# An adaptive layer-norm block on 8 cores: the attention residual leaves TensorE for GpSimd and ScalarE, and the bias rows become full products

## The chip, the cores and the metric

The kernel runs on the 8 cores of one Trainium2 chip. The 32 batch elements are split evenly, so every core works through 4 of them, with all the weights and without any exchange. The metric is the device time in microseconds of the slowest core.

## The reference, cut to what matters

```python
mod = (silu(c) @ wmod).reshape(32, 6, 1, 256)          # sa, ca, ga, sb, cb, gb: one row of 256 each per batch
h = layernorm(x) * (1 + ca) + sa                        # x: 32 x 512 x 256
# attention block, 16 heads of 16, linear attention:
q = (h @ Wq + bq) @ Wq2 + bq2;  k = (h @ Wk + bk) @ Wk2 + bk2;  v = (h @ Wv + bv) @ Wv2 + bv2
q = elu(q) + 1;  k = elu(k) + 1
S = k^T q  (per head);  out = (v S) / (sum(q * k) + 1e-6)
y = h + out @ Wo + bo                                   # the attention residual: h, not x
x = x + ga * (gamma * (y - mean(y)) * rsqrt(var(y) + 1e-3) + beta)
# feed-forward block with blockwise FP4 rounding of inputs, hidden values and weights:
h = layernorm(x) * (1 + cb) + sb
hid = silu(fp4(h) @ fp4(Wgate)^T) * (fp4(h) @ fp4(Wup)^T)      # 704 wide
x = x + gb * (fp4(hid) @ fp4(Wdown)^T)
```

## The kernel before, in words

A core takes its batches one after the other. A batch of 512 rows is four row tiles of 128 rows (index `t`, pairs `pair` of two tiles). Each step of the program is a small function, and `ORDER` lists by hand, for each engine, in which order the steps run: `name:batch:tile`. The order is fixed, so an instruction whose semaphore has not come holds up all that stands behind it on its engine. The steps of a batch are these.

- `norm` (ScalarE) writes the normalised rows `xn`. `turn_h` transposes them on TensorE into two PSUM banks, `tr_bank` (banks 0 and 1); ScalarE and VectorE scale them by `1 + ca` and split them into a high and a low part, `hT_hi` and `hT_lo`, both of the type float32r. `sa` is folded into bias rows.
- `project_qk` makes queries and keys of a row tile with six products of 512 columns. The bias row is a product of a selector `sel` and a table `rows`. Tiles 0 and 1 go to `qk_bank` (banks 2 and 3), tiles 2 and 3 to banks 0 and 1. `e_qk` (ScalarE, an exponential), `f_qk` (VectorE), `qk_prod` (GpSimd), `sum_heads`, `guard_qk`, `invert_qk` (VectorE) and `spread_r` (ScalarE, the tile `r_sp`) lead to the reciprocals, which `turn_r` transposes. `states`, `fold_v` and `attend` make the attention output `oT_f`.
- `project_o` multiplies it by `wo`. Into the same bank go the bias row and the residual: `hT_hi` and `hT_lo` are transposed back by products with a float32r identity, `identr`. This is `y`, in `qk_bank`.
- `y_stats`, `y_means`, `y_join`, `y_gain` and `y_add` are the layer norm of `y` and the gated sum `x1` (VectorE, with a small step on ScalarE and a power on GpSimd); `spread_g` and `spread_ln` spread rows of gains over the partitions; `modulate` on ScalarE and GpSimd makes the input of the feed-forward block.
- The feed-forward block goes by row tile: `turn_tail` transposes, `gate_up` (two halves of 12 products of 352 columns), `h_max` to `h_grid` on VectorE, `h_fit` and `h_fill` on GpSimd, `turn_hidden`, `down`, and `residual` on VectorE. It lags the attention by about a batch, and its steps stand in `ORDER` between those of the next batches. `w_max` to `w_turn` round and transpose the feed-forward weights during batches 0 and 1. In batch 0 TensorE has no feed-forward work, and `idle` issues small products instead.

The bias products use half of the array's rows each: `sel` and `rows` are stored twice, on partitions 0 to 63 and, by `side_rows`, on 64 to 127, and `half(n)` picks one. For the batches after the first, `bias_qk` opens two banks with a pair of such halves.

```python
def half(n):
    return slice(n * SIDE, (n + 1) * SIDE)      # SIDE = 64
...
for k in range(KC):                             # project_o, per row tile
    for part in hT:
        pe.matmul(y[:, k * P:(k + 1) * P], part[:, k, tile], identr[:], start=False, stop=False, ...)
for n in range(KC):
    last = pe.matmul(y, oT_f[:, n, tile], wo[:, n], start=False, stop=n == KC - 1, ...)
```

## Time and profile before

| | us |
|---|---|
| median of 3 runs | 252.9 (251.94 to 254.03) |
| the profiled execution's own time | 252.15 |
| its span, slowest core (7) | 250.4 |
| spans of the other cores | 247.8 to 250.4 |
| granted TensorE clock, mean of core 7 | 0.980 |

The span runs from the first to the last instruction of a core; 1.75 us of the profiled execution's time lie outside it. Busy times of TensorE are sums in which neighbouring products overlap, so the distance between two starts tells more of what a product takes than its own duration does. In the groups a name like `PE bank L1253` is an engine, the tile written, and a line of the program.

### The profile page before, as it was taken

Reading aid. Unit: us, or ns where it says so; the run is one execution under the profiler, and the core shown is the slowest. Engines: PE = TensorE matmul, PEld = TensorE weight load, DVE = VectorE, ACT = ScalarE, POOL = GpSimd, SP = SyncE. Lnnn points to the kernel's source line nnn. Section 1 sums busy time; section 2 is a strip of 40 time slices with the busy share of each in tenths; the row PEclk is TensorE's granted clock in tenths of the full one; section 3 lists DMA queues with packets and bytes.
Section 4 is the critical chain, followed back from the end, with each engine's and each line's share of the span. In section 5 each row is a group of like instructions: output and inputs, shape, how many; then the busy total and the mean of one; then the engine's idle time right before and its main releaser. Section 6 shows DMA issues by size and latency. Waiting matters only on the chain. (4 is left out here: it accounts for less than half of the span.)

```text
span 250.4 us, 5070 instructions; the slowest of 8 cores (247.8 to 250.4 us)
## 1 busy us (share of the span) xinstructions
PE 236.2 (94%) x1686; PEld 201.5 (80%) x1686; DVE 202.0 (81%) x453; ACT 136.0 (54%) x267; POOL 156.5 (62%) x181
## 2 busy tenths in 40 slices
PE   7697999999989999999999999999998899999984
PEld 7683468878678887889889888899897799889973
DVE  0377889999957999789998989788898888885871
ACT  2126356665686777966467683564437365425331
POOL 7417156858885848975962775474848866562360
PEclk9687999999999999999999999999999999999999
DMA  5998000200002000002000002000000010002002
GB/s 113 305 307 297 1 0 4 84 5 0 3 0 84 4 0 0 3 3 86 0 3 0 1 0 88 3 0 1 3 0 1 31 55 0 0 0 86 3 1 86
DMA packets 3491, 10.40 MB, mean 42 GB/s; under 512 B 644, under 2 KB 900, under 8 KB 3208
## 3 DMA queue, kind: packets, MB, share of 16 engines
q1 hardware_dynamic: 3464, 10.06, 12.7%
q8 instruction: 14, 0.23, 0.4%
q14 instruction: 13, 0.11, 0.1%
HBM read 7.96 MB, written 2.10 MB: 40 GB/s over the span
## 5 line engine op out<-in xcount | busy, mean ns | idle before, releaser
L1253 PE MATMUL bank<-wgu_hi,tailT_hi 128*128 128x352 f32 x128 | 43.9, 343 | 0.8 <-ACT tailT_hi L844 0.7
L645 POOL TENSOR_TENSOR hq<-hq_t,hq_ds 128x704 f32<-128x704 f32 (+1 forms) x17 | 23.3, 1375 | 30.1 <-DVE hq_t L1223 30.1
L1253 PE MATMUL bank<-wgu_lo,tailT_hi 128*128 128x352 f32 x128 | 41.2, 322 | 0.0
L1253 PE MATMUL bank<-wgu_hi,tailT_lo 128*128 128x352 f32 x128 | 41.2, 322 | 0.0
L1582 PE MATMUL bank<-wdn,hqT 128*128 128x256 f32 x128 | 30.2, 379 | 0.0
L852 ACT ACTIVATE sg<-bank 128x352 f32<-128x352 f32 x32 | 14.8, 464 | 24.9 <-PE bank L1253 24.7
L636 POOL TENSOR_TENSOR hq_v<-hh,hq_r 128x704 f32<-128x704 f32 (+1 forms) x17 | 22.3, 1317 | 7.0 <-DVE hq_r L1209 6.9
L1582 PEld LDWEIGHTS bank<-wdn,hqT 128*128 128x128 f32 x128 | 23.7, 190 | 2.8
L1253 PEld LDWEIGHTS bank<-wgu_hi,tailT_hi 128*128 128x128 f32 x128 | 24.0, 188 | 2.1 <-ACT tailT_hi L844 1.0
L1253 PEld LDWEIGHTS bank<-wgu_lo,tailT_hi 128*128 128x128 f32 x128 | 24.0, 188 | 0.4
L1253 PEld LDWEIGHTS bank<-wgu_hi,tailT_lo 128*128 128x128 f32 x128 | 24.0, 188 | 0.0
L1184 DVE TENSOR_TENSOR hh<-sg,bank 128x352 f32<-128x352 f32 x32 | 16.6, 517 | 7.7 <-PE bank L1253 3.0
L1582 PE MATMUL bank<-wdn,tailH 128*128 128x256 f32 x64 | 16.8, 385 | 2.2 <-DVE y_out L1234 2.1
L1504 PE MATMUL bank<-wo,oT_f 128*128 128x256 f32 x64 | 17.2, 392 | 0.0
L1216 DVE SCALAR_TENSOR_TENSOR hq_t<-hq_a,hq_v 128x704 f32<-128x704 f32 (+1 forms) x17 | 15.0, 890 | 1.6 <-ACT hq_a L859 1.5
L859 ACT ACTIVATE hq_a<-hq_v 128x704 f32<-128x704 f32 (+1 forms) x17 | 12.9, 759 | 6.0 <-POOL hq_v L636 5.9
L757 ACT ACTIVATE e_qk<-bank,neg_one 128x512 f32<-128x512 f32 x16 | 11.0, 690 | 9.1 <-PE bank L1433 4.8
L865 ACT ACTIVATE hqT<-bank 128x512 f32<-128x512 f32 x16 | 9.6, 597 | 11.7 <-PE bank L1569 11.6
L840 ACT ACTIVATE tailH<-bank 128x256 f32<-128x256 f32 x16 | 6.1, 381 | 16.9 <-PE bank L1540 14.0
L600 POOL TENSOR_TENSOR qk_prod<-f_qk 128x256 f32<-128x256 f32 x16 | 11.7, 743 | 5.1 <-DVE qks L1029 3.6
L1582 PEld LDWEIGHTS bank<-wdn,tailH 128*128 128x128 f32 x64 | 11.4, 189 | 4.3 <-ACT tailH L840 2.1
L1192 DVE TENSOR_REDUCE hq_m<-hh 128x44 f32<-128x704 f32 (+1 forms) x17 | 14.3, 840 | 0.4
(194 smaller groups left out, 648.3 us busy)
## 6 DMA issues: line engine op xcount, KB each, us to landing
x_in<-in_x SPq DMA_DIRECT2D x4, 512.0 KB, 3.5
...
```

The source lines that it names most:

```text
L600: pool.tensor_tensor(qk_prod[:, t % 2], f_qk[:, t, 0:D], f_qk[:, t, D:], ALU.mult).then_inc(S["prod_ready"], 1)
L636: pool.tensor_tensor(blocks(hq_v[:, t % 2, c]), blocks(hh[:, t % 2, c]), spread(hq_r[:, t % 2, g]), ALU.mult).then_inc(S["hq_v_ready"], 1)
L645: pool.tensor_tensor(blocks(hq[:, t % 2, c]), blocks(hq_g[:, c]), spread(hq_ds[:, t % 2, g]), ALU.mult).then_inc(S["hq_ready"], 1)
L757: act.activation(e_qk[:, t % 2], qk_banks[t][:], ACT.Exp, bias=neg_one[:]).then_inc(S["e_ready"], 1)
L852: act.activation(sg[:, h], g_bank[:, 0:HALF], ACT.Silu).then_inc(S["sg_ready"], 1)
L859: act.activation(hq_a[:, c], hq_v[:, t % 2, c], ACT.Abs, scale=ROUND_K).then_inc(S["hq_a_ready"], 1)
L1184: dve.tensor_tensor(hh[:, t % 2, h * HALF:(h + 1) * HALF], sg[:, h], u_bank[:, 0:HALF], ALU.mult).then_inc(S["hh_ready"], 1)
L1192: dve.tensor_reduce(out=hq_m[:, g], in_=blocks(hh[:, t % 2, c]), axis=AX.X, op=ALU.max, apply_absolute_value=True).then_inc(S["hq_m_ready" ...
L1216: dve.scalar_tensor_tensor(hq_t[:, c], hq_a[:, c], ROUND_MIN, hq_v[:, t % 2, c], ALU.max, ALU.subtract).then_inc(S["hq_t_ready"], 1)
L1253: last = pe.matmul(out_, a, w, start=n == 0, stop=n == len(pairs) - 1)
L1504: last = pe.matmul(y, oT_f[:, n, tile], wo[:, n], start=False, stop=n == KC - 1, skip_group_check=True)
L1582: last = pe.matmul(d_bank[:, 0:D], a, wdn[:, j], start=j == DH, stop=j == DH - 1)
```

## The change

1. The residual leaves TensorE. After the transposes of a batch have read `xn`, GpSimd multiplies it in place by `1 + ca`, spread over the partitions (`scale_x`, four operations of 128 x 256 per batch). ScalarE copies the result into the PSUM banks in which the output projection accumulates (the new ScalarE step `residual`, two operations of 128 x 512 per batch). The 64 `identr` products of the kernel are gone.
2. `y` moves from banks 2 and 3 to banks 0 and 1 (`y_bank`), which are also the banks of the transposes. So `turn_h` of the next batch waits until `x1` of this one is complete. `spread_ln` moves to banks 2 and 3.
3. The bias products use all 128 partitions and one copy of the rows; `half`, `side_rows` and `bias_qk` are gone. Each row tile gets a bias product of its own in `project_qk` (512 columns) and in `project_o` (256 columns).
4. `1 + ca` becomes one more row of the table, with one more product per batch (256 columns) and one more copy on ScalarE, `ca_bc`. The two operations that split the rows are 1792 elements wide instead of 1536.
5. `r_sp` has a tile of its own and no longer shares one with `xn`.
6. All four orders are new. Where rows are numbered below, the number is the place on the engine.

On TensorE, batch 1, the output projection opens like this before (`bank` is any PSUM bank, `rows` and `sel` the bias rows and their selector, `[waits ...]` the semaphores waited on):

```order
224 L1494 MATMUL bank<-rows,sel 128x512 [waits o_ready,rows_side_ready,wvs_lo_ready,bvs_ready]
225 L1494 MATMUL bank<-rows,sel 128x512
226 L1501 MATMUL bank<-identr,hT_hi 128x128
227 L1501 MATMUL bank<-identr,hT_lo 128x128
228 L1501 MATMUL bank<-identr,hT_hi 128x128
229 L1501 MATMUL bank<-identr,hT_lo 128x128
230 L1504 MATMUL bank<-wo,oT_f 128x256 x2
```

and like this after:

```order
198 L1499 MATMUL bank<-rows,sel 128x256 [waits y_in_ready,o_ready]
199 L1501 MATMUL bank<-wo,oT_f 128x256 x2
200 L1499 MATMUL bank<-rows,sel 128x256 [waits y_in_ready]
201 L1501 MATMUL bank<-wo,oT_f 128x256 x2
202 L1270 MATMUL bank<-wgu_hi,tailT_hi 128x352 [waits sg_ready,tail_lo_ready,tail_hi_ready]
```

Per row tile the four `identr` products make way for one 256-column bias product; the two 64-row openers are gone, and `y_in_ready` (the write by ScalarE) is a new wait. A half of `gate_up:0:0` now stands between the two pairs of row tiles.

On TensorE, batch 1 to 2, the last product of the output projection and the transposes of the next batch (`xn`), before:

```order
248 L1501 MATMUL bank<-identr,hT_lo 128x128
249 L1504 MATMUL bank<-wo,oT_f 128x256 x2
250 L1406 MATMUL bank<-ident,xn 128x128 [waits norm1_ready,gb_ready,ln_bc_ready]
251 L1406 MATMUL bank<-ident,xn 128x128
252 L1406 MATMUL bank<-ident,xn 128x128 [waits norm1_ready]
```

and after (`xq` belongs to `turn_tail:-:0.1`, `dn_a` to the last `w_turn`, the two 512- and 256-column products of `rows` to `spread_ln`; left out are further products of `gate_up:0:1.0`):

```order
217 L1501 MATMUL bank<-wo,oT_f 128x256 x2
218 L1538 MATMUL bank<-ident,xq 128x128 [waits xq_ready,tail_lo_ready]
219 L1538 MATMUL bank<-ident,xq 128x128
220 L1509 MATMUL bank<-rows,sel 128x512 [waits wvs_lo_ready,bvs_ready]
221 L1510 MATMUL bank<-rows,sel 128x256
222 L1399 MATMUL bank<-ident,dn_a 128x128 [waits w_hi_ready,w_q_ready]
223 L1399 MATMUL bank<-ident,dn_a 128x128 x3
224 L1270 MATMUL bank<-wgu_hi,tailT_hi 128x352 [waits sg_ready,tail_lo_ready,tail_hi_ready]
...
236 L1420 MATMUL bank<-ident,xn 128x128 [waits norm1_ready,x1_ready]
```

The transposes now wait for `x1_ready`, so for the last `y_add` of the batch before, where they waited for two copies on ScalarE.

On GpSimd, batch 0 (`dn_v` and `gu_a` belong to the preparation of the feed-forward weights, `rstd` and `nmr` to the statistics), before:

```order
33 L594 TENSOR_TENSOR xb<-x_in,g_bc 128x256 [waits wvT_ready,g_bc_ready,bvT_ready,rows_lo_ready]
34 L600 TENSOR_TENSOR qk_prod<-f_qk 128x256 [waits qks_ready,f_ready]
35 L594 TENSOR_TENSOR xb<-x_in,g_bc 128x256 [waits g_bc_ready] x3
36 L573 TENSOR_TENSOR gu_a<-gu_v,w_s 128x1024 [waits w_g_ready]
37 L566 TENSOR_TENSOR dn_v<-dn_x,w_r 128x1408 [waits w_r_ready]
38 L521 TENSOR_TENSOR rstd<-ve,half_neg 128x4 [waits norm1_ready,ve1_ready]
39 L525 TENSOR_TENSOR nmr<-nm,rstd 128x4 [waits nm1_ready,rstd1_ready]
40 L573 TENSOR_TENSOR gu_a<-gu_v,w_s 128x768 [waits w_g_ready]
41 L581 TENSOR_TENSOR rstd<-ve,half_neg 128x2 [waits ve2_ready]
42 L573 TENSOR_TENSOR dn_a<-dn_v,w_s 128x1408 [waits w_g_ready]
```

and after:

```order
30 L570 TENSOR_TENSOR gu_v<-gu_x,w_r 128x768 [waits w_r_ready]
31 L611 TENSOR_TENSOR qk_prod<-f_qk 128x256 [waits qks_ready,f_ready] x2
32 L598 TENSOR_TENSOR xb<-x_in,g_bc 128x256 [waits wvT_ready,g_bc_ready,bvT_ready,rows_lo_ready]
33 L598 TENSOR_TENSOR xb<-x_in,g_bc 128x256 [waits g_bc_ready] x3
34 L570 TENSOR_TENSOR dn_v<-dn_x,w_r 128x1408 [waits w_r_ready]
35 L605 TENSOR_TENSOR xn<-xn,ca_bc 128x256 [waits hT_mm,norm1_ready,ca_bc_ready] x4
36 L525 TENSOR_TENSOR rstd<-ve,half_neg 128x4 [waits norm1_ready,ve1_ready]
37 L529 TENSOR_TENSOR nmr<-nm,rstd 128x4 [waits nm1_ready,rstd1_ready]
38 L585 TENSOR_TENSOR rstd<-ve,half_neg 128x2 [waits ve2_ready]
39 L577 TENSOR_TENSOR gu_a<-gu_v,w_s 128x1024 [waits w_g_ready]
```

The four `scale_x` operations (`xn<-xn,ca_bc`) stand behind `w_fit:0:3`, and the statistics of the attention output (`L581` before, `L585` after) come to stand around `w_fill:0:1` (the first `gu_a`), which was ahead of them.

The diff, cut to its core (of `ORDER` only two lines of TensorE's are shown):

```diff
     "tensor": """
...
-        project_o:1:0 project_o:1:1 turn_tail:-:0.1 spread_ln:1:0 project_o:1:2 project_o:1:3 turn_h:2:0 gate_up:0:1.0
...
+        project_o:1:2 project_o:1:3 turn_tail:-:0.1 spread_ln:1:0 w_turn:0:5 gate_up:0:1.0 turn_h:2:0 gate_up:0:1.1
...
-        r_sp = xn
+        r_sp = sb("r_sp", [P, T, D])
...
+        y_bank = bank[0:2]
+        ln_bank = bank[2:4]
...
+            def scale_x(b, t):
+
+                reached(pool, "ca_bc_ready", b, 1, 0)
+                reached(pool, "norm1_ready", b, T, t)
+                reached(pool, "hT_mm", b, 1, 0)
+                pool.tensor_tensor(xn[:, t], xn[:, t], ca_bc[:], ALU.mult).then_inc(S["xr_ready"], 1)
...
+                reached(act, "ca_mm", b, 1, 0)
+                reached(act, "xr_ready", b, T, T - 1, T)
+                act.activation(ca_bc[:], tr_bank[1][:, 0:D], ACT.Copy).then_inc(S["ca_bc_ready"], 1)
...
             def norm(b, t):
...
-                reached(act, "rT_mm", b, KC, KC - 1, KC)
+                reached(act, "y_in_ready", b, KC, t // 2, KC)
...
+            def residual(b, pair):
+
+                reached(act, "xr_ready", b, T, 2 * pair + 1)
+                reached(act, "o_ready", b, KC, pair)
+                act.activation(y_bank[pair][:].rearrange("p (t d) -> p t d", t=2), xn[:, 2 * pair:2 * pair + 2],
+                               ACT.Copy).then_inc(S["y_in_ready"], 1)
...
             def turn_h(b, _):
 
-                reached(pe, "ln_bc_ready", b, 1, 0, 1)
-                reached(pe, "gb_ready", b, 1, 0, 1)
+                reached(pe, "x1_ready", b, T, T - 1, T)
...
+                pe.matmul(qk_banks[t][:], sel[:, b], rows[:, R_QK:R_QK + 2 * D], start=False,
+                          stop=True).then_inc(S["qk_mm"], 1)
...
-                    for n in range(2):
-                        pe.matmul(qk_bank[n][:], sel[half(n), b],
-                                  rows[half(n), R_YB:R_YB + D].unsqueeze(1).broadcast_to([SIDE, 2, D]),
-                                  start=True, stop=True)
-                y = qk_bank[t // 2][:, t % 2 * D:(t % 2 + 1) * D]
+                reached(pe, "y_in_ready", b, KC, t // 2)
+                y = y_bank[t // 2][:, t % 2 * D:(t % 2 + 1) * D]
                 tile = slice(t * P, (t + 1) * P)
-                for k in range(KC):
-                    for part in hT:
-                        pe.matmul(y[:, k * P:(k + 1) * P], part[:, k, tile], identr[:], start=False, stop=False,
-                                  skip_group_check=True)
+                pe.matmul(y, sel[:, b], rows[:, R_YB:R_YB + D], start=False, stop=False, skip_group_check=True)
```

## Rows read from the trace of the kernel before

**Rows 1.** The page, section 1: busy time of each engine.

```profile
PE 236.2 (94%) x1686; PEld 201.5 (80%) x1686; DVE 202.0 (81%) x453; ACT 136.0 (54%) x267; POOL 156.5 (62%) x181
```

**Rows 2.** The windows view, core 7, four stages; busy us (instructions) of each engine.

```profile
27.46:61.07 33.61, 32.77 (x325) 26.28 (x324) 31.50 (x66) 19.64 (x38) 22.52 (x20) 1.00 0.05 17
61.07:93.46 32.39, 31.11 (x249) 25.80 (x249) 27.94 (x79) 23.11 (x51) 22.10 (x33) 1.00 0.06 17
93.46:141.54 48.08, 47.51 (x346) 41.30 (x345) 43.02 (x101) 33.30 (x62) 35.06 (x42) 1.00 0.04 12
141.54:190.30 48.76, 48.76 (x354) 43.15 (x353) 41.90 (x89) 26.55 (x51) 30.84 (x34) 1.00 0.03 12
```

**Rows 3.** The page, section 4: the chain that ended last, by engine.

```profile
PE 8%; issue 5%; POOL 4%; DVE 1%; POOLq 0%; ACT 0%; DVEq 0%; ACTq 0%
```

**Rows 4.** Timeline, TensorE, batch 1: start us, us, operation.

```profile
81.12 0.51 PE L1494 MATMUL bank<-rows,sel 64*128 64x512 f32 x2
81.56 0.33 PE L1501 MATMUL bank<-identr,hT_hi 128*128 128x128 f32 x1
...
82.78 0.41 PE L1501 MATMUL bank<-identr,hT_hi 128*128 128x128 f32 x1
...
83.37 1.08 PE L1504 MATMUL bank<-wo,oT_f 128*128 128x256 f32 x4
...
84.59 0.49 PE L1511 MATMUL bank<-rows,sel 64*128 64x512 f32 x1
...
85.30 0.28 PE L1501 MATMUL bank<-identr,hT_lo 128*128 128x128 f32 x1
...
86.94 1.08 PE L1504 MATMUL bank<-wo,oT_f 128*128 128x256 f32 x4
```

**Rows 5.** Timeline, TensorE, batch 1: query and key projection.

```profile
63.11 0.50 PE L1415 MATMUL bank<-rows,sel 64*128 64x512 f32 x2
63.54 0.50 PE L1429 MATMUL bank<-wqk_hi,hT_hi 128*128 128x512 f32 x1
63.87 0.40 PE L1429 MATMUL bank<-wqk_lo,hT_hi 128*128 128x512 f32 x1
64.10 0.39 PE L1429 MATMUL bank<-wqk_hi,hT_lo 128*128 128x512 f32 x1
```

**Rows 6.** Timeline, TensorE: starts of three steps.

```profile
61.07 0.50 PE L1415 MATMUL bank<-rows,sel 64*128 64x512 f32 x2 [0.40 <-DVE hT_lo L1021]
...
87.86 1.04 PE L1406 MATMUL bank<-ident,xn 128*128 128x128 f32 x8
...
93.46 0.50 PE L1415 MATMUL bank<-rows,sel 64*128 64x512 f32 x2
```

**Rows 7.** Timeline, VectorE: second x1 writes of batches 0, 1, 2.

```profile
61.63 0.86 DVE L1115 SCALAR_TENSOR_TENSOR x1g<-bank,rstd,xb 128x256 f32<-128x256 f32 x2
...
93.94 0.87 DVE L1115 SCALAR_TENSOR_TENSOR x1g<-bank,rstd,xb 128x256 f32<-128x256 f32 x2
...
138.56 0.87 DVE L1115 SCALAR_TENSOR_TENSOR x1g<-bank,rstd,xb 128x256 f32<-128x256 f32 x2
```

**Rows 8.** Groups of instructions by form, VectorE: busy us, mean ns.

```profile
L1103 DVE SCALAR_TENSOR_TENSOR bank<-bank,mv,g_bc 128x256 f32<-128x256 f32 x16 | 6.9, 479 | 0.1
...
L1125 DVE BATCH_NORM_STATS2 stat<-x1g 128x6 f32<-128x256 f32 x16 | 5.9, 414 | 0.0
```

**Rows 9.** Groups of instructions by form, GpSimd and ScalarE.

```profile
L594 POOL TENSOR_TENSOR xb<-x_in,g_bc 128x256 f32<-128x256 f32 x16 | 12.1, 779 | 1.6 <-ACT g_bc L734 1.6
...
L734 ACT ACTIVATE g_bc<-bank 128x512 f32<-128x512 f32 x4 | 2.4, 594 | 1.3 <-PE bank L1395 1.3
```

**Rows 10.** Timeline, GpSimd and VectorE, 116 to 119 us.

```profile
116.58 0.67 DVE L1159 SCALAR_TENSOR_TENSOR xq_t<-xq_a,xq_v 128x512 f32<-128x512 f32 x1
116.73 1.76 POOL L645 TENSOR_TENSOR hq<-hq_t,hq_ds 128x704 f32<-128x704 f32 x1 [2.20 <-DVE hq_t L1223]
...
117.60 1.45 DVE L1167 SCALAR_TENSOR_TENSOR xq_g<-xq_a,xq_t 128x512 f32<-128x512 f32 x1
```

More of the change, by code:

```diff
@@ new lines @@
+        h_fill:0:0.- x1_stats:1:0 modulate:1:0 h_fit:0:1.- project_qk:2:0 modulate:1:1 project_qk:2:1 h_fill:0:1.-
+        project_qk:2:2 project_qk:2:3 x_fill:0:3 x1_stats:1:1 shift:2:0 shift:2:1 shift:2:2 x_fit:1:1 scale_x:2:0
+        h_fit:0:2.- scale_x:2:1 scale_x:2:2 shift:2:3 h_fill:0:2.- x_fill:1:1 h_fit:0:3.- modulate:1:2 scale_x:2:3
+        modulate:1:3 h_fill:0:3.- stats:3:0 y_stats:2:0 x_fit:1:3 h_fit:1:0.- y_stats:2:1 x1_stats:2:0 h_fill:1:0.-
+        x_fill:1:3 modulate:2:0 h_fit:1:1.- project_qk:3:0 project_qk:3:1 modulate:2:1 project_qk:3:2 x1_stats:2:1
@@ new lines @@
+        h_fill:1:1.- project_qk:3:3 modulate:2:2 x_fit:2:1 h_fit:1:2.- shift:3:0 h_fill:1:2.- x_fill:2:1 modulate:2:3
+        scale_x:3:0 h_fit:1:3.- scale_x:3:1 shift:3:1 h_fill:1:3.- x_fit:2:3 scale_x:3:2 scale_x:3:3 h_fit:2:0.-
+        y_stats:3:0 h_fill:2:0.- x_fill:2:3 shift:3:2 shift:3:3 h_fit:2:1.- x1_stats:3:0 y_stats:3:1 h_fill:2:1.-
+        modulate:3:0 modulate:3:1 h_fit:2:2.- x1_stats:3:1 x_fit:3:1 h_fill:2:2.- x_fill:3:1 modulate:3:2 h_fit:2:3.-
+        modulate:3:3 h_fill:2:3.- h_fit:3:0.- x_fit:3:3 h_fill:3:0.- x_fill:3:3 h_fit:3:1.- h_fill:3:1.- h_fit:3:2.-
@@ L649, in _ @@
                 set_rows=set_rows, w_fit=w_fit, w_fill=w_fill, stats=stats, y_stats=y_stats,
[L650 removed]
+                x1_stats=x1_stats, shift=shift, scale_x=scale_x, project_qk=project_qk, modulate=modulate, x_fit=x_fit,
                 x_fill=x_fill, h_fit=h_fit, h_fill=h_fill))
@@ L1586, in _ @@
                 set_c=set_c, idle=idle, set_qk=set_qk, set_qk_row=set_qk_row, set_rows=set_rows, set_v=set_v,
-                set_bv=set_bv, w_turn=w_turn, spread_g=spread_g, turn_h=turn_h, bias_qk=bias_qk, project_qk=project_qk, states=states,
-                turn_r=turn_r, fold_v=fold_v, attend=attend, project_o=project_o, spread_ln=spread_ln, turn_tail=turn_tail,
+                set_bv=set_bv, w_turn=w_turn, spread_g=spread_g, turn_h=turn_h, project_qk=project_qk, states=states, turn_r=turn_r,
+                fold_v=fold_v, attend=attend, project_o=project_o, spread_ln=spread_ln, turn_tail=turn_tail,
                 gate_up=gate_up, turn_hidden=turn_hidden, down=down))
```

295 lines of the change are left out of this document (137 added, 158 removed).

## The prediction

> **What bounds the kernel now.** I read the engine totals first, then the same totals by stage, then the chain that ended last, and then TensorE in order of time. The totals show TensorE at 94% and VectorE at 81% [rows 1]. By stage the picture splits [rows 2]. From 27 to 61 us (batch 0, no feed-forward work yet) VectorE is busy 31.5 of 33.6 us, and TensorE's busy time contains the small `idle` products. From 61 us on TensorE is full: 31.1 of 32.4 us and 47.5 of 48.1 us in the next two stages, with VectorE at 27.9 and 43.0. The chain by engine covers little beyond the end (TensorE 8%, GpSimd 4%) [rows 3]: the last dozen microseconds are the hand-over of the last row tile between engines, which the change does not touch. So work taken from TensorE counts from batch 1 on, and in batch 0 only what stands on VectorE counts.
>
> **What leaves TensorE.** In the output projection of batch 1 two half-height bias products open the banks, 81.12 to 81.56: 0.44 us. In the second row tile the four `identr` products take 82.78 to 83.37, 0.59 us, and the `wo` products the rest [rows 4]. In their place comes one bias product of 256 columns. The trace has none of this form; a full-height product of 512 columns steps by 0.23 us and the first behind another kind by 0.33 [rows 5], so 0.12 + 0.10 = 0.22 us. Saved: 4 x (0.59 - 0.22) + 0.44 = 1.9 us per batch. In the query and key projection a pair of halves costs 0.43 us and makes the next product 0.10 us slower [rows 5]; two pairs are 1.06 us. Four full products at 0.23 are 0.92: 0.1 us saved. `spread_ln` takes 84.59 to 85.30 with one `identr` product in it [rows 4], about 0.6 us; full products are 0.23 + 0.12 + 0.10: 0.15 saved. `spread_g` saves as much on its first product and adds 0.12 for `1 + ca`. With what the openers and closers hold up around them I take 2.4 us per batch (bounds 2.1 and 2.7). Three batches lie in stages where TensorE is full: **-7.2 us** (-6.3 to -8.1). In batch 0 it is worth nothing.
>
> The row says that a pair of 64-row products takes 0.43 us and more, where one full product steps by 0.23 [rows 5]. The Trainium skill (TensorE: Matmul & The Clock Gate, "Why this matters for your kernels") says that products with a small contraction, put on different row groups, run at the same time. By that rule a pair would cost one step, 0.23 us, and four full products instead of two pairs would add 0.46 us per batch to the projection instead of saving 0.1. The trace shows the pair started together but does not show that gain.
>
> **What comes on GpSimd and ScalarE.** GpSimd gets 16 products of 128 x 256; the same form with the same operands takes 0.78 us [rows 9], so 12.5 us, 3.1 per batch. ScalarE gets 8 copies of 128 x 512 at 0.59 us [rows 9] and 4 smaller ones, about 6.3 us, and loses 1.5 us of `side_rows`. A copy from SBUF into PSUM is not in the trace; between the same copy the other way (0.59) and twice that I take 0.6. Most of this lies beside other work: ScalarE is busy 33.3 of 48.1 us in the fullest stage, GpSimd 35.1 [rows 2]. In the projection `y_in_ready` needs a product on GpSimd that is done before `attend` ends and one copy, 0.6 us, behind `o_ready`; for batches 1 to 3 half a `gate_up` (1.9 us) or other feed-forward work stands there. I cost it at nothing for those, and 0.6 us where that cover is gone.
>
> **What the new wait costs.** `turn_h` now waits for `x1` of the batch before, because `y` sits in the transposes' banks. What stands behind it on TensorE is everything: the next feed-forward half and the next projection.
>
> Batch 0 to 1. Before, the projection of batch 1 began at 61.07, released by VectorE's `hT_lo` [rows 6], while the second `x1` write only began at 61.63 [rows 7]. In the new order VectorE must do `y_gain` (2 x 0.48), `y_add` (0.87) and the `x1` statistics (2 x 0.41) of the second pair ahead of `hT_lo` [rows 7, 8]: 2.6 us, less 0.2 for overlapping starts. The row of `1 + ca` and the wider split add about 0.8 us; one step and one grid of the weight preparation, about 2.3 us, move into earlier idle time, but a reduction of 0.9 moves the other way and about 0.4 us of that idle time is not free. Sum: 2.4 + 0.8 - 1.0 = **+2.2 us**. Bounds: 0, if TensorE's earlier end of batch 0 (some 2 us) shortens VectorE's stalls; and +4.8, if `x1` stays complete at 62.49 (61.63 + 0.86 [rows 7]) and transposes and splits take their 3.4 us behind it.
>
> Batch 1. (a) GpSimd has `scale_x`, 3.1 us, in the same queue ahead of `modulate` and so of `qk_prod`; part falls in gaps, and I take +1.2 us on the path to the reciprocals. (b) `attend` now stands ahead of the first half of `gate_up`, which used to cover the wait for `rT`: +0.6. (c) After the last product of the projection VectorE needs statistics 0.8, means 0.3, `tailT_lo` 0.4 and `y_add`, `y_gain`, `y_add` at 0.87 to 0.96: 4.2 us. In front of `turn_h` stand 0.2 + 0.4 + 0.4 + 1.9 = 2.9 us of other products: +1.2 with signals. (d) `h_step` and `h_grid` (0.9 us each) stand behind that chain, so `hq` comes late for `turn_hidden:0:0`: +0.9. Sum **+3.9 us**. Upper bound for (c): in the profile `x1` was complete at 94.81 (93.94 + 0.87 [rows 7]), 7.0 us behind the start of `turn_h` at 87.86 [rows 6], so 4 us beyond the cover. Lower bound of all four together: 1.0.
>
> Batch 2 to 3. The cover is 0.4 + 1.7 + 1.9 = 4.0 us against the same 4.2 and a fuller VectorE: +0.5. Before, `x1` was complete at 139.43 [rows 7]. The order of ScalarE has six table loads where it had eight, which takes two away around the projection of batch 2: -0.5. General friction, since VectorE must now fit 43.0 us into about 45.7: **+0.3**.
>
> **Sum.** -7.2 + 2.2 + 3.9 + 0.5 - 0.5 + 0.3 = -0.8 us. The profiled execution took 252.15, so 251.35; it lies 0.75 below the median of the three runs, from which the sum would be 252.1. I take 251.7.
>
> **Rivals.**
>
> *A, the new orders hold their covers.* The four waits of batch 1 come to 1.0 and batch 0 costs nothing more than 0.5. Then -7.2 + 0.5 + 1.0 + 0.3 = -5.4: 247.3. For it: TensorE's saving is real in the rows, two table loads go, and the waits are worked out from sums of operations that overlap. Against it: VectorE is at 94% in batch 0 [rows 2], and the wait is a hard dependency.
>
> *B, the chain of `x1` becomes the bound; the slower side.* The place is `turn_h` of batches 1 to 3. Price: +4.8 at batch 0, +4.0 and 2.7 for the rest of batch 1, +1.9 at batch 2 (139.43 against `turn_h` three microseconds earlier), 0.6 for late copies into the banks: 14.0 - 7.2 = +6.8, or 259.3; halfway, 256. It decides once VectorE reaches the two `y_add` more than 7.2 us late in the sum over the three batches. For it: that is how late they were in the profile. Against it: there they were not wanted sooner.
>
> *C, GpSimd and VectorE hold each other up.* An `x_grid` took 1.45 us, started while GpSimd ran an `h_fill` of 1.76, where the like-sized `x_step` just before took 0.67 [rows 10]. If a third of the 16 new GpSimd operations did 0.7 us of that to VectorE, it would be 3.7 us, of which VectorE's idle tenth takes little: about 255. For it: the row. Against it: most operations in those groups show their usual length. The Trainium skill (SBUF — State Buffer, "SBUF: two separate sides") says that a VectorE operation with two SBUF inputs and a GpSimd operation that reads SBUF lock each other out for a whole instruction; the trace agrees in that one place with a stretch of 0.8 us.
>
> *D, the saving does not count at all,* because VectorE sets the pace in every stage: then the new VectorE work (0.8) is all that is left: 253.5.
>
> **Chances.** The sum as it stands 0.38, A 0.34, B and C together 0.20, D 0.08. The likeliest single story is the sum; its own range is 249.5 to 254. A measurement of this kernel can tell about 1% (2.5 us) from no change. Faster by over 1% (below 250.4): all of A and a sixth of the sum, 0.40. Slower by over 1% (above 255.4): most of B and half of C, 0.20. The rest is 0.40. The range for 8 in 10 reaches from 246.5 to 257.
>
> **What would show it.** In the changed kernel: TensorE's busy total down by about 12 us; a row tile of the projection stepping by about 0.95 us instead of 1.3; the first product of `project_qk:1:0` near 63.5 us; TensorE idle in front of `turn_h:2:0` for about a microsecond, released by `x1`; the projection of batch 2 beginning near 96.5; and batches 2 and 3 each about 2 us shorter than before. It is wrong if the projection of batch 1 begins before 61 (A), if `turn_h` waits for more than 3 us at a time (B), or if VectorE's operations with two SBUF inputs lengthen by a tenth (C).

## The result and the profile after

| 20 runs each, taken in turn | before | after |
|---|---|---|
| median, us | 252.34 | 254.19 |
| ratio, 95% interval | | 1.0061 (1.0040 to 1.0082) |
| the profiled execution's own time, us | 252.15 | 255.81 |
| its cores' spans, us | 247.8 to 250.4 | 249.5 to 254.1 |
| its granted TensorE clock, by core | 0.979 to 0.986 | 0.951 to 0.971 |

The change makes the kernel 0.6% slower; 251.7 us had been forecast, slightly faster than before. (In some executions of any of these kernels, pairs of cores or more show a clock near 0.87 throughout; the comparisons leave such executions out and call the others undisturbed.)

The page after (core 0, the slowest), its busy totals, the granted clock in 40 slices and the chain that ended last:

```profile
PE 233.9 (92%) x1634; PEld 201.9 (79%) x1634; DVE 205.4 (81%) x454; ACT 137.3 (54%) x275; POOL 171.1 (67%) x196
...
PEclk9795996899997989999999999999999999999999
...
PE 54%; issue 8%; DVE 7%; POOL 6%; ACT 1%; POOLq 0%; DVEq 0%; ACTq 0%
```

On this core TensorE's busy total is 2.3 us under that of [rows 1] (on core 7, with a better clock, 5.6), not 12, and its clock has dents in slices 7, 8, 13 and 15 that the kernel before does not have (those in the first four, both kernels have). The view of the cores says where to look:

```profile
core 0: 254.1 us, clock 0.951
core 1: 250.9 us, clock 0.971
...
core 3: 249.6 us, clock 0.967
...
core 7: 249.5 us, clock 0.967
```

All cores run the same program. Core 7 ends 0.9 us sooner than the slowest core did before, core 0 3.7 us later, and the metric is the slowest. So there are two questions: what the change does to the clock, and what it does apart from the clock.

**The clock.** Windows of 10 us on core 0 of the changed kernel (the third number from the right is the granted clock; 1.00 is 2.4 GHz, and a value between is a mixture of that and 1.2):

```profile
40.00:50.00 10.00, 9.16 (x79) 8.58 (x66) 5.55 (x11) 4.37 (x7) 9.00 (x9) 0.66 0.17 54
...
70.00:80.00 10.00, 7.44 (x115) 6.35 (x115) 7.08 (x18) 6.88 (x14) 8.87 (x13) 0.88 0.04 5
80.00:90.00 10.00, 10.00 (x52) 9.01 (x50) 8.74 (x27) 7.15 (x15) 7.34 (x11) 0.90 0.15 51
90.00:100.00 10.00, 9.31 (x54) 7.97 (x53) 9.83 (x28) 6.64 (x17) 5.05 (x7) 0.91 0.00 0
```

In the kernel before, all eight cores show 1.00 in every such window from 30 to 110 us. In the changed kernel every core has a fall between 40 and 100 us, at places that differ from core to core: on cores 0, 1 and 2 there is one at 40 to 50 us, on the other five the first comes at 50 to 70, and all eight show one at 80 to 100. What one costs can be read in batch 0. TensorE on core 0 and, below, on core 7, which shows 1.00 from 30 to 50 us:

```profile
41.06 0.40 PE L1277 MATMUL bank<-bvT,s_f 128*32 128x1 f32 x16 [0.84 <-DVE s_f L1077]
41.38 2.07 PE L1476 MATMUL bank<-s_f,wvT 128*128 128x128 f32 x8
43.25 2.77 PE L1317 MATMUL bank<-ident 128*128 128x128 f32 x12
45.81 1.53 PE L1462 MATMUL bank<-ident,r_sp 128*128 128x128 f32 x8
```

```profile
39.74 0.31 PE L1277 MATMUL bank<-bvT,s_f 128*32 128x1 f32 x16 [0.90 <-DVE s_f L1077]
39.97 1.16 PE L1476 MATMUL bank<-s_f,wvT 128*128 128x128 f32 x8
40.97 1.50 PE L1317 MATMUL bank<-ident 128*128 128x128 f32 x12
42.42 1.09 PE L1462 MATMUL bank<-ident,r_sp 128*128 128x128 f32 x8
```

The same eight products take 2.07 us on one core and 1.16 on the other, the twelve `idle` products 2.77 and 1.50. From the first of the eight to `turn_r` (`ident,r_sp`) it is 4.43 us against 2.45, and batch 0 has no feed-forward work to fill such a delay.

**Where TensorE newly stands.** The waits of TensorE on core 7 from 28 to 125 us:

```profile
PE bank L1420 <- DVE x1g L1132: 2.0, 1, 2.0
PE bank L1538 <- DVE wgu_lo L1032: 1.4, 1, 1.4
PE bank L1277 <- DVE t_v L980: 1.2, 1, 1.2
PE bank L1450 <- DVE f_qk L1055: 1.1, 1, 1.1
PE bank L1277 <- DVE s_f L1077: 0.9, 1, 0.9
```

Of these only the one for `f_qk` was there before. The 2.0 us are the new wait of `turn_h:1:0` for `x1`. The 1.2 us stand between `set_v` and `set_bv` at 36 to 37 us: the old order had two row tiles of the projection there, the new one puts the two steps side by side. The 0.9 us are ahead of `fold_v`, where four idle steps stood.

**Stage by stage.** Stages on core 7 before (first fence), on core 7 after (second; its clock is 0.95 in the first two stages) and, for later, on core 0 of the run e1 (third), where it is 1.00 throughout. The borders are the first query and key product of batches 0 to 3 and the second `x1` write of batch 3:

```profile
27.46:61.51 34.05, 33.21 (x328) 26.47 (x326) 31.94 (x67) 20.07 (x38) 22.96 (x20) 1.00 0.05 17
61.51:93.89 32.38, 31.11 (x251) 25.79 (x249) 27.93 (x79) 23.00 (x51) 22.09 (x33) 1.00 0.06 17
93.89:142.21 48.32, 47.75 (x350) 41.43 (x348) 43.26 (x101) 33.54 (x63) 35.30 (x41) 1.00 0.04 12
142.21:192.43 50.22, 49.51 (x360) 44.27 (x359) 43.28 (x92) 28.07 (x56) 31.61 (x35) 1.00 0.03 12
192.43:250.40 57.97, 52.41 (x297) 47.24 (x295) 42.28 (x88) 23.15 (x48) 31.09 (x29) 1.00 0.08 28
```

```profile
26.57:61.68 35.11, 30.79 (x313) 26.82 (x311) 31.91 (x72) 20.40 (x40) 27.59 (x26) 0.95 0.05 17
61.68:94.73 33.05, 30.10 (x237) 25.82 (x237) 28.64 (x78) 24.42 (x54) 25.68 (x36) 0.95 0.06 17
94.73:139.87 45.14, 45.09 (x331) 40.68 (x329) 40.07 (x94) 31.47 (x63) 35.16 (x41) 0.98 0.04 13
139.87:192.24 52.37, 52.37 (x373) 47.65 (x374) 46.59 (x100) 30.94 (x62) 39.43 (x42) 1.00 0.04 14
192.24:249.50 57.26, 50.79 (x277) 43.28 (x275) 40.99 (x84) 22.36 (x47) 29.85 (x29) 0.99 0.07 26
```

```profile
26.34:61.79 35.45, 33.73 (x348) 29.29 (x347) 32.64 (x73) 20.38 (x40) 25.73 (x25) 1.00 0.06 16
61.79:94.84 33.05, 29.05 (x236) 24.79 (x237) 28.30 (x78) 24.33 (x54) 26.27 (x37) 1.00 0.06 17
94.84:139.29 44.45, 44.40 (x331) 40.01 (x329) 40.46 (x94) 31.69 (x63) 35.27 (x41) 1.00 0.04 13
139.29:191.66 52.37, 52.37 (x373) 47.67 (x374) 46.60 (x100) 30.89 (x62) 39.43 (x42) 1.00 0.04 14
191.66:249.10 57.44, 50.80 (x277) 43.27 (x275) 41.00 (x84) 22.35 (x47) 29.85 (x29) 1.00 0.07 26
```

By the first two fences: batch 0 +1.1, batch 1 +0.7, batch 2 -3.2, batch 3 up to `x1` +2.2, the rest -0.7 us, together +0.1; and the first border comes 0.9 sooner. That 0.9 us is chance: the first border lies between 24.8 and 27.5 us on the eight cores before, at 26.3 on average, and between 24.5 and 28.6 after, at 26.5 on average. Core 7 is also one of the two with the least loss in batch 0: on average over the eight cores batch 0 takes 36.1 us where it took 34.1, so +2.0. The stages of batches 1 and 2 and of batch 3 up to the second `x1` write are much steadier: before, each agrees on all cores to within 0.1 us.

Batches 2 and 3 have to be read together, because the new orders move feed-forward work across the border: 13 more of TensorE's products stand in the fourth stage, 19 fewer in the third, and 20 fewer in the last. Those 20 were done ahead, and the last stage still is only 0.7 us shorter: TensorE's idle time there grew from 5.6 to 6.5 us.

The projection itself does what was counted. TensorE, batch 2, core 7:

```profile
123.10 0.36 PE L1499 MATMUL bank<-rows,sel 128*128 128x256 f32 x1
123.30 1.03 PE L1501 MATMUL bank<-wo,oT_f 128*128 128x256 f32 x4
123.97 0.47 PE L1499 MATMUL bank<-rows,sel 128*128 128x256 f32 x1
124.28 1.02 PE L1501 MATMUL bank<-wo,oT_f 128*128 128x256 f32 x4
```

From one group of `wo` products to the next it is 0.98 us, where it was 1.31: the group ahead of the one at 83.37 in [rows 4] began at 82.06.

```profile
82.06 1.08 PE L1504 MATMUL bank<-wo,oT_f 128*128 128x256 f32 x4
```

### The profile page after: what moved, and what is told of

Read it like the earlier page. It is cut to its first block, busy times and chain, and to the rows that moved or that the text cites. A ratio compares the mean times of both kernels' runs of the same rounds, so it can differ in the third digit from the quotient of the medians.

```text
span 254.1 us, 5014 instructions; the slowest of 8 cores (249.5 to 254.1 us)
## 1 busy us (share of the span) xinstructions
PE 233.9 (92%) x1634; PEld 201.9 (79%) x1634; DVE 205.4 (81%) x454; ACT 137.3 (54%) x275; POOL 171.1 (67%) x196
## 4 chain that ended last, share of the span: by engine, by line
PE 54%; issue 8%; DVE 7%; POOL 6%; ACT 1%; POOLq 0%; DVEq 0%; ACTq 0%
PE bank L1270 21%; PE bank L1580 12%; PE bank L1436 6%; PE bank L1501 4%; PE bank L1567 2%; PE bank L1462 1%; POOL hq_v L647 1%; POOL hq L656 1%; PE bank L1538 1%; PE bank L1439 1%; PE bank L1530 1%; PE bank L1476 1%; DVE hq_t L1233 1%; POOL h2m L619 1%; POOL xq L638 1%
## 5 line engine op out<-in xcount | busy, mean ns | idle before, releaser
L1270 PE MATMUL bank<-wgu_hi,tailT_hi 128*128 128x352 f32 x128 | 45.2, 353 | 2.0 <-ACT tailT_hi L859 0.8
L525 POOL TENSOR_TENSOR rstd<-ve,half_neg 128x2 f32<-128x2 f32 (+1 forms) x12 | 12.0, 1003 | 13.7 <-ACT ve L673 13.7
L1580 PE MATMUL bank<-wdn,tailH 128*128 128x256 f32 x64 | 17.1, 390 | 1.7 <-DVE y_out L1251 1.2
L874 ACT ACTIVATE hq_a<-hq_v 128x704 f32<-128x704 f32 (+1 forms) x17 | 12.8, 755 | 6.0 <-POOL hq_v L647 5.9
L1240 DVE SCALAR_TENSOR_TENSOR hq_t<-hq_a,hq_t 128x704 f32<-128x704 f32 (+1 forms) x17 | 15.8, 932 | 0.2
L611 POOL TENSOR_TENSOR qk_prod<-f_qk 128x256 f32<-128x256 f32 x16 | 14.2, 900 | 1.3 <-DVE f_qk L1055 0.8
```

Source lines behind the costliest of these rows:

```text
L611: pool.tensor_tensor(qk_prod[:, t % 2], f_qk[:, t, 0:D], f_qk[:, t, D:], ALU.mult).then_inc(S["prod_ready"], 1)
L1240: dve.scalar_tensor_tensor(hq_g[:, c], hq_a[:, c], ROUND_MIN, hq_t[:, c], ALU.max, ALU.subtract).then_inc(S["hq_g_ready"], 1)
L1270: last = pe.matmul(out_, a, w, start=n == 0, stop=n == len(pairs) - 1)
L1580: last = pe.matmul(d_bank[:, 0:D], a, wdn[:, j], start=j == DH, stop=j == DH - 1)
```

## The experiments

Each was timed in turn with the kernel before on the same chip. "Slowest" and "mean" are averages, over the undisturbed runs, of the slowest core's span and of all cores' spans.

| run | ratio, 95% interval | slowest, us | mean, us | mean clock |
|---|---|---|---|---|
| changed kernel | 1.0061 (1.0040 to 1.0082) | 252.1 | 250.3 | 0.966 |
| e1, nine idle steps more | 0.9985 (0.9966 to 1.0004) | 250.4 | 249.4 | 0.981 |
| e9b, the first five of them | 1.0016 (0.9993 to 1.0039) | 250.3 | 249.2 | 0.979 |
| e10b, the last four | 1.0061 (1.0033 to 1.0089) | 251.5 | 249.4 | 0.979 |
| e3, without `scale_x` | 1.0069 (1.0039 to 1.0100) | 252.6 | 250.1 | 0.973 |
| e4, y in banks 2 and 3 | 1.0085 (1.0054 to 1.0117) | 253.1 | 250.4 | 0.977 |
| e2, before without `identr` products | 0.9946 (0.9925 to 0.9966) | 249.4 | 248.0 | 0.980 |
| e6, before without `y_gain` | 1.0012 (0.9990 to 1.0035) | 250.5 | 249.1 | 0.984 |
| e7, before without both | 0.9889 (0.9876 to 0.9902) | 247.3 | 246.0 | 0.985 |
| e5, before with five idle steps fewer | 0.9984 (0.9965 to 1.0002) | 249.8 | 248.9 | 0.983 |
| e8, new operations, old orders | 1.0508 (1.0490 to 1.0526) | 262.8 | 261.4 | 0.969 |

The kernel before had a slowest core of 250.7 and a mean of 249.4 beside e1 to e4, 250.3 and 249.0 beside e5 to e8, 250.0 and 248.8 beside e9b and e10b.

### e1, e9b, e10b: is it the clock?

```diff
-        idle:0:0 set_v set_bv spread_g:0:0 states:0:0 fold_v:0:0
+        idle:0:0 set_v idle:0:12 idle:0:13 idle:0:14 set_bv spread_g:0:0 states:0:0 idle:0:15 idle:0:16 fold_v:0:0
...
-        spread_ln:0:0 turn_h:1:0
+        spread_ln:0:0 idle:0:17 idle:0:18 idle:0:19 idle:0:20 turn_h:1:0
```

> The changed kernel with nine more idle steps (pairs of small products) on TensorE in batch 0: three between set_v and set_bv, two ahead of fold_v, four ahead of turn_h:1:0, where TensorE waits 1.3, 0.9 and 2.0 us. Theory CLOCK (the changed kernel is as fast as the kernel before on a core whose clock stays up, and what it loses is the clock falling to half on some cores behind those waits): the mean granted clock rises from 0.966 to 0.975 or more, the span of the slowest core comes down by 1.5 to 3 us, ratio to the kernel before 0.995 to 1.000. Theory WAITS (the loss is the waits for VectorE themselves): filling them changes nothing, ratio 1.004 to 1.008, or worse if the idle products delay real ones.

Ratio 0.9985, clock 0.981, the slowest core 1.7 us sooner than in the changed kernel. Not one real instruction was changed. Of the changed kernel's 152 undisturbed core spans 121 show a clock under 0.97, of e1's 96 none. CLOCK was right, WAITS wrong. Only core 1 of the profiled eight still has a fall between 30 and 110 us (0.83 at 70 to 80). With the clock held up batch 0 takes 35.8 us on average over the eight cores, against 36.1 in the changed kernel and 34.1 before: 1.7 us of what batch 0 lost has nothing to do with the clock. And where the changed kernel happened to keep a clock of 0.975 or more (11 cores), its span was 249.1 us on average, that of the kernel before 249.4.

Which wait is it? A first pair of runs, e9 with the five idle steps at 36 to 41 us and e10 with the four at 57, told nothing: nearly all their cores stood at a clock of 0.87.

> The changed kernel with only the first five of the nine idle steps: three between set_v and set_bv and two ahead of fold_v (36 to 41 us). If the clock falls because of the two waits there, this gives back most of the loss: no core falls between 40 and 50 us, ratio 0.998 to 1.002, clock 0.975 and up. If the 2.0 us ahead of turn_h:1:0 are the cause, falls stay at 55 to 70 and 80 to 100 us, ratio 1.003 to 1.007.

> The changed kernel with only the last four of the nine idle steps, ahead of turn_h:1:0 (57 us). If the wait there is the cause: no falls after 60 us, ratio 0.998 to 1.002. If the first two waits are: falls at 40 to 50 us stay, ratio 1.003 to 1.007. If both matter, this and the run with the first five each give back a part, and the two parts together the 0.0076 of the run with all nine.

They were repeated:

> Again the changed kernel with only the first five idle steps (36 to 41 us), since in the last comparison nearly all cores ran at a clock of 0.87, the kernel before too. If the waits there pull the clock down: no falls between 40 and 50 us and few later, ratio 0.998 to 1.002, clock 0.975 and up. If the wait ahead of turn_h:1:0 does: falls after 55 us stay, 1.003 to 1.007.

> Again the changed kernel with only the last four idle steps, ahead of turn_h:1:0 (57 us). In the last comparison its few cores at a high clock showed 0.96 to 0.986 and spans of 248.0 to 253.7 us. If the wait there is the cause: ratio 0.998 to 1.002. If the first two waits are: some cores stay at 0.96, ratio 1.003 to 1.007.

The first five alone bring back most of the loss. Of the eight profiled cores four then show no fall from 30 to 110 us, and four a single one at 50 to 80; none falls at 40 to 50, and their spans are 248.5 to 250.6 us. With the last four alone, four cores fall at 40 to 50 us, core 0 to 0.72, and it ends at 251.9 against 247.9 to 249.9 for the rest. The falls at 80 to 100 us, which all eight cores of the changed kernel show, are gone in both. So the fall that costs most is the one in batch 0, behind the waits at 36 to 41 us. The two intervals just touch (up to 1.0039 and from 1.0033), but the traces of the other runs say the same: in the changed kernel, in e3 and in e4 the slowest core is one that shows 0.66 at 40 to 50 us, in e10b the one with 0.72. The falls at 80 to 100 us are gone in e3 and e4 too, and neither is faster for it. And the mean clock does not tell the time: it is 0.979 in e9b and in e10b alike.

### e5: the kernel before with fewer idle products

```diff
-        states:0:0 idle:0:0 idle:0:1 idle:0:2 idle:0:3 fold_v:0:0 idle:0:4 turn_r:0:0
+        states:0:0 fold_v:0:0 turn_r:0:0
```

> The kernel before with five of its idle steps gone (idle:0:0 to 0:4, the small products between states and fold_v and ahead of turn_r in batch 0), so that TensorE stands for some 2 us at 40 us. Nothing of the change is in it. Theory CLOCK: some cores now show a granted clock under 0.97 (none does in the kernel before), with a fall to 0.66 or 0.83 in the slice from 40 to 50 us, and the slowest core ends 1 to 3 us later, ratio 1.003 to 1.010. Theory WAITS: idle products only fill waits; without them nothing changes, 0.998 to 1.001.

A miss in the time, but not in the stages. TensorE now waits 1.0 us ahead of `fold_v` and, 2.6 us later, 1.2 ahead of `turn_r`. Six cores keep a clock of 1.00 and take 34.0 us for batch 0, as before, so the two waits by themselves cost nothing. Cores 2 and 6 show 0.83 at 40 to 50 us and take 35.1: the fall costs 1.1 us. Batch 0 on cores 0 and 2:

```profile
26.76:60.80 34.04, 31.01 (x307) 24.18 (x306) 31.84 (x67) 20.03 (x38) 22.96 (x20) 1.00 0.05 17
24.70:59.83 35.13, 32.40 (x308) 25.62 (x306) 32.23 (x67) 20.21 (x38) 23.00 (x20) 0.95 0.05 17
```

Both cores had begun batch 0 early, at 24.7 and 25.2 us, and end at 248.7 and 249.4, so the slowest core shows nothing of it, and no core shows 0.66. The changed kernel has two waits of about the same size, also 2.6 us apart, at other places in the order. Why its clock falls lower, and on more cores, was not settled.

### e4: turn_h without the wait for x1

```diff
-        y_bank = bank[0:2]
+        y_bank = bank[2:4]
-        ln_bank = bank[2:4]
+        ln_bank = bank[0:2]
...
-                reached(pe, "x1_ready", b, T, T - 1, T)
+                reached(pe, "ln_bc_ready", b, 1, 0, 1)
+                reached(pe, "gb_ready", b, 1, 0, 1)
```

> The changed kernel with y back in banks 2 and 3 and spread_ln in banks 0 and 1, so that turn_h doesn't wait for x1 of the batch before; spread_ln steps stand a little earlier or later in two orders for it. Theory WAITS: the 2.0 us of idle TensorE ahead of turn_h:1:0 and about 1 us in batch 1 go, the projection of batch 1 still waits for x1 of tiles 0 and 1; time falls by 2 to 3 us, ratio 0.994 to 0.998. Theory CLOCK: the largest gap goes, but those of 1.3 and 0.9 us ahead of set_bv and fold_v stay and the clock still falls on some cores at 40 to 50 us; time falls by 1 to 2 us, ratio 0.998 to 1.002, mean clock about 0.970. Theory GPSIMD (the new GpSimd work holds VectorE up): no change, 1.004 to 1.008.

No theory got this: 1.0085. (In this kernel y lacks the residual, probably because nothing opens banks 2 and 3 over all 512 columns ahead of ScalarE's write, for which e8 has two products. The instructions are the same, so their times should not hang on it.) The wait for `x1` now stands ahead of the projection, and in place of the 2.0 us ahead of `turn_h:1:0` TensorE waits there 1.1 us for `ln_bc` (core 2):

```profile
PE bank L1422 <- ACT ln_bc L815: 1.1, 1, 1.1
```

`turn_h:1:0` starts 58.23 - 45.37 = 12.9 us behind `attend:0:0`, against 57.49 - 43.76 = 13.7 on core 7 of the changed kernel, and the projection of batch 1 17.1 us behind it against 17.9. But core 7 has a fall of the clock in that stretch. On cores 0 and 1 of the changed kernel, which have none there, and on all eight of e10b it is 17.15 us, against 17.07 in e4. So the wait for `x1` cost about 0.1 us, and the fall behind it 0.3 to 0.8 on cores 3 to 7. Batch 1 (33.1 us) is as long as in e1. No core falls at 50 to 70 us any more, but five fall at 40 to 50, as CLOCK had said; the two with 0.66 there end at 253.0 and 251.9 us, the other six at 248.8 to 250.8.

### e3: without scale_x

```diff
-        scale_x:0:0 scale_x:0:1 scale_x:0:2 scale_x:0:3
...
-                reached(act, "xr_ready", b, T, 2 * pair + 1)
+                reached(act, "hT_mm", b, 1, 0)
```

> The changed kernel without the 16 GpSimd products scale_x: the residual then lacks the factor 1 + ca. Theory GPSIMD (the 12 us of new GpSimd work are on the path to the reciprocals, or lengthen VectorE's operations): time falls by 2 to 4 us, ratio 0.990 to 0.998. Theories WAITS and CLOCK: it falls by under 1 us, ratio 1.002 to 1.006.

1.0069: 16 operations off GpSimd buy next to nothing in the new orders. On the five cores whose clock holds in batch 1 it takes 32.8 to 32.9 us, against 33.05 in e1, and batches 2 and 3 are as long as there; the slowest core, 252.7 us, is the one with 0.66 at 40 to 50 us. ScalarE's copies stayed in this run, so it says nothing of their price. The products `qk_prod` take 900 ns each in the changed kernel and 743 before; without `scale_x` they take 902, so that lengthening is not its doing either. The group in the changed kernel:

```profile
L611 POOL TENSOR_TENSOR qk_prod<-f_qk 128x256 f32<-128x256 f32 x16 | 14.2, 900 | 1.3 <-DVE f_qk L1055 0.8 <-DVE qks L1046 0.5
```

### e2, e6, e7: what is a saving worth?

```diff
-                for k in range(KC):                     # e2 and e7
-                    for part in hT:
-                        pe.matmul(y[:, k * P:(k + 1) * P], part[:, k, tile], identr[:], ...)
...
-        y_gain:1:0                                      # e6 and e7: all 8 steps, 16 operations
```

> The kernel before without its 64 identr products (the residual is left out of y), all else and all orders as they were. What TensorE's saving alone is worth: by my sum 3 batches x 4 x 0.59 = 7.1 us, so 245.2, ratio 0.972. If VectorE sets the pace (the saving doesn't count) 251 to 252.5, ratio 0.996 to 1.000. If the tail of the last batch doesn't see the saving of batch 3, 2 x 2.4 = 4.8 us, ratio 0.981.

> The kernel before without the 16 y_gain operations of VectorE (0.48 us each, 1.9 us per batch; x1 then lacks the subtraction of the mean and the factor of the gains). Theory PACE (between the projection's last product and x1 it is VectorE that sets the pace, so that what TensorE saves turns into waiting): the end comes 3 to 6 us sooner, ratio 0.976 to 0.988, more than the 1.2 us that leaving out 64 products of TensorE gave. Theory FULL (TensorE is full and sets the pace, and its saving was lost otherwise): at most 1.5 us sooner, 0.994 to 1.000.

> The kernel before without the 64 identr products and without the 16 y_gain operations (x1 then lacks the residual of y, its mean and its gains). Theory PACE: the two engines take turns at the end of each batch, so both savings together bring clearly more than their sum, 6 to 10 us, ratio 0.960 to 0.976. Theory FULL: the sum of the two single runs or less.

The residual simply left out of the old kernel, with nothing in its place, is worth 0.5%: 1.4 us on the slowest core. The stages of batches 0 to 3 on core 0 of e2, with borders as above:

```profile
26.76:60.90 34.14, 31.48 (x311) 24.72 (x310) 31.85 (x67) 20.23 (x38) 22.53 (x21) 1.00 0.05 17
60.90:93.28 32.38, 29.76 (x236) 23.89 (x234) 27.95 (x79) 22.95 (x51) 21.76 (x32) 1.00 0.06 17
93.28:140.81 47.53, 46.50 (x333) 39.41 (x332) 43.07 (x101) 33.52 (x64) 35.25 (x41) 1.00 0.04 13
140.81:190.40 49.59, 48.80 (x347) 42.84 (x345) 43.13 (x92) 27.88 (x55) 31.53 (x36) 1.00 0.03 12
```

With `idle` and feed-forward products standing where they did, batch 1 takes 32.38 us, exactly as before, though TensorE is busy 1.35 us less; batch 2 gives 0.8 and batch 3 0.6. In batch 1 TensorE now waits 1.1 us for `ln_bc` at `turn_h:2:0`, and ahead of its first product 1.9 us for `hT_lo`, where it waited 0.4 [rows 6]. On three of the eight cores the clock falls behind that wait (0.83 to 0.87 at 60 to 70 us) and batch 1 takes 33.9 us; and batch 0 takes 33.6 us on most cores, 0.4 less than before. Without those falls the removal would be worth some 1.8 us (an estimate: 0.4 + 0 + 0.8 + 0.6). A full-looking TensorE was not what set the pace. But neither was VectorE: with 16 operations of 0.48 us gone from it (e6) nothing moves, so PACE fell too. Both together give 3.0 us on the slowest core, more than the sum of the single runs, against FULL, but far from the 6 to 10 of PACE, and batch 1 is still 32.29 us (57.87 to 90.16). In these orders each engine waits for another at some place in each batch. Which chain holds batch 1 at 32.3 us was not settled.

### e8: the new operations in the old orders

```diff
-        turn_r:0:0 side_rows stats_join:1:0
+        turn_r:0:0 residual:0:0 residual:0:1 stats_join:1:0
...
+                    for pair in range(KC):
+                        pe.matmul(y_bank[pair][:], sel[:, b], rows[:, R_QK:R_QK + 2 * D], start=True,
+                                  stop=True).then_inc(S["y_open_mm"], 1)
```

> The new operations in the old orders: residual by GpSimd and ScalarE, full-height bias products, the row of 1 + ca, but y in banks 2 and 3 as in the kernel before, opened by two full products of 512 columns per batch ahead of attend, and all four orders as in the kernel before with the new steps put in where their inputs are ready (the idle products too stand as they did). Theory CLOCK: the cover by idle products is back, clock 0.979 and up. The time then shows the mechanism without the new orders: by the run without the residual at most 1.2 us of gain, less some for the new work, 251.3 to 252.5, ratio 0.996 to 1.001. Theory WAITS or GPSIMD: 254 and more, since the new work stands in the same queues.

264.7 us, 12.8 more than before and beyond every expectation. The waits on core 1:

```profile
ACT bank L798 <- POOL xn L603: 7.5, 3, 5.0
POOL rstd L583 <- ACT ve L683: 6.9, 3, 3.8
...
PE bank L1435 <- DVE hT_lo L1036: 4.8, 1, 4.8
```

ScalarE's copy waits for GpSimd's products up to 5.0 us, and all that is queued behind it waits too. The stages take 37.5, 36.1, 50.6 and 54.3 us up to `x1` of batch 3 (34.1, 32.4, 48.3 and 50.2 before), while the last is 57.9 as before. Some of it is clock (0.969), most is not: the quickest core of its four undisturbed runs still needs 259.4. At the places that it was given in the old orders the new work is anything but free, and the new orders hide most of it; whether other places in the old orders would do so too was not tried.

### e11, e12, e13: the last row tiles

e11 puts `project_o:3:2` and `3:3`, their copy and the steps up to `x1` ahead of `gate_up:2:1`; e12 and e13 exchange the tails of the orders.

```diff
-        gate_up:2:1.0 gate_up:2:1.1 project_o:3:2 turn_hidden:2:0 project_o:3:3
+        project_o:3:2 project_o:3:3 gate_up:2:1.0 gate_up:2:1.1 turn_hidden:2:0
```

> The changed kernel with the nine idle steps, and in batch 3 the second pair of the output projection, its copy into the bank and the steps up to x1 put ahead of gate_up:2:1 on all engines. In the kernel before and four variants with its orders the last output came 55.7 to 55.8 us behind the start of the second x1 write of batch 3; in the changed kernel and the run with idle products 55.0. Theory LATE (what TensorE saves in batch 3 is lost because that write comes no sooner, at 192.2 against 192.4, and the tail behind it has a fixed length): the write comes 2 to 4 us sooner, at 188 to 190, and the end with it, ratio 0.984 to 0.992. Theory TAIL (the last row tiles are bound by their own work on VectorE and GpSimd): the write comes sooner but the end does not, ratio 0.997 to 1.002.

> The changed kernel with the nine idle steps, and from about the second x1 write of batch 3 on with the order of the kernel before on all four engines (the last 44 steps of TensorE, 49 of ScalarE, 25 of GpSimd, 78 of VectorE; the same steps, so nothing else changes). In the changed kernel the last five transposes turn_tail follow each other at 9.8, 8.7, 8.6 and 8.4 us, in the kernel before at 7.3, 8.6, 7.8 and 6.5. Theory ORDER (the new order of the tail gives back what batch 2 won): the last output comes 2 to 3 us sooner, ratio 0.987 to 0.992. Theory FIXED (the tail is as long as its work, and the lead of TensorE ahead of it is worth nothing): 0.997 to 1.001, as with the nine idle steps alone.

> The mirror of the run with the old tail: the kernel before, with the new order in its tail (the last 44 steps of TensorE, 31 of ScalarE, 18 of GpSimd, 55 of VectorE). Theory ORDER: it becomes 1 to 3 us slower, ratio 1.004 to 1.012. Theory FIXED: 0.999 to 1.002.

e11 had no undisturbed run. Its 6 cores at a clock of 0.979 to 0.985 took 252.1 to 255.1 us, e1's 249.4. The write did come sooner, here on core 1 (e1: 52.4 us behind the first product of batch 3, now 46.6):

```profile
184.32 0.87 DVE L1133 SCALAR_TENSOR_TENSOR x1g<-bank,rstd,xb 128x256 f32<-128x256 f32 x2
```

but the stretch behind it grew from 57.4 to 67.7 us; the feed-forward work put off had to be done there. e12 had two undisturbed runs, 254.95 and 255.47 us against a median of 251.7 beside it, e13 one, 261.46. In e12 the tail takes the old steps to a tenth (7.3, 8.6, 7.8, 6.4 us between the last `turn_tail`), behind an `x1` write at the same 191.67, and ends 2 us later than e1. So ORDER fell for e12, which was to end sooner, and missed the size for e13, which lost nearly 10 us where 1 to 3 were expected. The new tail is the better one for the new kernel. That each tail fits the lead which its own order has built up would explain both, but was not shown. LATE fell as well. What is left is what the stages show: TensorE's work done ahead of time in batch 3 does not shorten the end.

## Why the prediction was wrong

**The step that failed first is one it lacks: the clock.** It priced every new wait of TensorE as the time waited. Three of them, 1.2, 0.9 and 2.0 us in batch 0, were followed by stretches at 1.2 GHz, and the metric takes the worst of eight cores. e1 against the changed kernel: 1.7 us on the slowest core, 0.9 on the mean one. With the clock held up the kernel before and the changed one cannot be told apart (0.9985). Where the two can be separated, the wait was cheap and the fall was dear: nothing against 1.1 us in e5, 0.1 against up to 0.8 at `turn_h:1:0`.

**"Three batches lie in stages where TensorE is full: -7.2 us"** is the step that failed in the sum. The saving per row tile was read well (0.33 us measured, 0.37 forecast; with the openers 1.8 us per batch, where 2.4 with its surroundings was taken), but a share of 96 to 100% in [rows 2] does not mean that TensorE sets the pace. e2 measures it: with the products gone and nothing in their place, 1.4 us, a fifth of 7.2, and a quarter if its falls of the clock are taken out. Batch 0, where the saving was to be worth nothing, even gave 0.4 of it. That is rival D, to which 0.08 was given, as far as TensorE goes; its reason, VectorE as the pace-maker, fell with e6.

**"Cost at nothing"** held for GpSimd's products in the new orders (e3); ScalarE's copies, 0.60 us each as forecast, were not tried apart. In the old orders, at the places given them there, the new operations cost over 12 us (e8), which the forecast had nowhere; it named cover for the projection only.

**The waits.** Batch 0 to 1: +2.2 forecast; +2.0 measured on average over the eight cores, of which +1.7 stay with the clock held up (e1), so this term was about right. Batch 1, saving and waits together: -2.4 + 3.9 = +1.5 forecast, +0.7 measured; the wait of `turn_h:2:0` for `x1` that it made so much of did not come, TensorE waited 1.4 us at the first `turn_tail` instead. The 2.0 us for `x1` came a batch earlier, at `turn_h:1:0`, and by e4 and e10b they cost about 0.1 us apart from the clock. The projection of batch 1 began at 61.7 to 64.7 us, at 62.6 on average, where 63.5 was forecast; that of batch 2 at 94.7 on core 7 and 99.4 on core 0, where 96.5 was forecast.

**Batches 2 and 3** were to be 2 us shorter each. They are 3.2 shorter and 2.2 longer up to `x1`, with the last stage 0.7 shorter: together 1.7 (2.3 in e1), not the 4.5 of the sum.

**The sum** of -0.8 comes close to the -0.9 of core 7, and that is luck: those 0.9 us are the early start of that core, whose stages add up to +0.1. With the clock held up (e1) batch 0 costs 1.7 and batch 1 0.7, and the rest gives 2.3 to 2.5: about zero, where the sum had -0.8. It came that near because its errors cancel: 7.2 us of saving, of which the removal alone brings 1.4, against the waits of batch 1, which it made too dear. (Rivals A and D start from 252.7 us, the sum from 252.5; nothing here hangs on it.) Rival A did not come about though the covers held better than in the sum, nor did B (no new wait over 2.0 us). C fell with e3: the VectorE operations that it spoke of, `hq_t` with two inputs from SBUF, average 943 ns over the two lines (at 704 elements) where they averaged 913 before, 3% and not a tenth, though one of the lines alone grew by 8%; without the 16 products they average 909. The Trainium skill's rule on that port (SBUF — State Buffer, "SBUF: two separate sides") has such a pair lock each other out for a whole instruction; with 16 more GpSimd operations in the kernel the total shows next to none of it.

**The bias products** behaved as the row said. On core 7 the four full ones of batch 1 stand 1.61, 1.60 and 1.61 us apart:

```profile
63.12 0.39 PE L1439 MATMUL bank<-rows,sel 128*128 128x512 f32 x1
64.73 0.39 PE L1439 MATMUL bank<-rows,sel 128*128 128x512 f32 x1
```

From the first product at 61.68 to the end of the fourth tile's, 67.94 + 0.23, it is 6.5 us, where it was 6.7 (61.07 to 67.74): 0.2 saved, 0.1 forecast. By the rule that products on different row groups run at once (the Trainium skill, TensorE: Matmul & The Clock Gate, "Why this matters for your kernels") it should have become 0.5 longer.
